# Fused attention and FFN in one kernel: activations placed at another remainder of 512 bytes than their weights

## The chip, the cores and the metric

The kernel runs on one core of one Trainium2 chip. The metric is the device time of one execution in microseconds (us), as the median of several runs; a run is from start to end of the program on that core. One more run is recorded by the hardware profiler, and that record is read below.

## What is computed

A gated linear attention with four heads over 4 sequences of 1024 tokens, added to its input and normalised, then an FFN with ternary weights, added and normalised again. Sizes: D = 256, four heads of 64 (keys) and 128 (values), FFN width 1024. All is float32.

```python
def _L0_attn_ref(x, Wq, Wk, Wv, Wg, gk_w1, gk_w2, gk_b, Wo, rms_w):
    ...
    q, k, v = x @ Wq * scale, x @ Wk, x @ Wv        # split into 4 heads
    g = log_sigmoid(x @ gk_w1 @ gk_w2 + gk_b) / 16
    # per head: S = exp(g_t) * S + k_t v_t^T ; o_t = q_t S
    o = o * rsqrt(mean(o * o) + EPS) * rms_w
    return (o * silu(x @ Wg)) @ Wo

def _L0_ffn_ref(x, w1_w, w1_s, w2_w, w2_s, h1_w, h1_s, h2_w, h2_s, w3_w, w3_s):
    h = silu(_tlin(x, w1_w, w1_s)) * _tlin(x, w2_w, w2_s)
    h = gelu(_tlin(h, h1_w, h1_s))
    h = gelu(_tlin(h, h2_w, h2_s))
    return _tlin(h, w3_w, w3_s)

x = _layernorm(x + attn(x))
x = _layernorm(x + ffn(x))
```

(The block is shortened; `_tlin(x, w, s)` is `x @ w.T * s`.)

## The kernel before

**Tiles and stages.** The 4096 tokens are cut into 8 tiles (`NT`) of 512 rows (`TOK`): 128 tokens of each of the 4 sequences. The first stage runs attention over all 8 tiles, the second the FFN over all 8 tiles. Each engine has its own program, a function under `block`, with the work of a tile written out in order and a loop over the middle tiles; engines meet in semaphores. Nothing is placed or ordered by a scheduler.

**Products in two halves.** TensorE multiplies in `float32r`, a rounded form of float32. To keep accuracy an operand is split in a rounded part (`_hi`) and the rest (`_lo`). In attention each product with x or with Wo is three matmuls (`split_product`, L400 to L409): `wa_hi` with `x_hi`, `wa_hi` with `x_lo`, `wa_lo` with `x_hi`. Feature groups (q, k and the gate) have the weights `wa_*` loaded as the stationary operand and x as the moving one; token groups (v and the output gate) have x loaded and `wa_*` moving. There are 4 feature groups and 8 token groups a tile, of 6 matmuls with 512 columns each. In the FFN the weights are ternary and need no split, so each product is two matmuls, with `h_hi` and with `h_lo` (`product`, L658 to L667): w1 and w2 (`w123r`) with `x1t_hi`/`x1t_lo`, the first hidden weight `wh1r` with `ha_hi`/`ha_lo`, the second, `wh2r`, with `hb_hi`/`hb_lo`, all with 512 moving columns. The last layer (L741) loads the activations `ha_hi`/`ha_lo`, written anew by the third layer, and moves `w3r` (a part of `w123r`), 256 columns. Before each matmul comes the load of its 128x128 weights, which can run beside the matmul ahead of it.

**Counts in the FFN.** Per tile: 64 matmuls in the first layer (8 blocks, w1 and w2, 2 chunks, hi and lo), 128 in each of the two hidden layers (8 blocks, 8 chunks, hi and lo), 64 in the last.

**Placement.** `sbuf_tensor` places tensors one behind the other in each partition of the on-chip memory, in the order in which they are asked for, each start rounded up to 32 bytes. The attention tensors (`a_`) are given free again, and the FFN's (`b_`) are placed from the same start over them. Slices of weights and activations that a matmul reads start at steps of 512 bytes or multiples of it, so all slices of one tensor have the same remainder of 512.

Remainders of 512 of the byte addresses at which operands of TensorE start:

```
tensor                          before   after
w123r (w1, w2, w3)                 128     128
wa_hi, wa_lo                       160     160
x_hi, x_lo                         160     416
gk1_a, gk1_b, gk2_s, rank          160     416
q, k, q2, att, state, vg, kt       160     416
wo_hi, wo_lo, ogt_hi, ogt_lo       448     192
x1t_hi, x1t_lo                     160     160
wh1r, wh2r                         160     160
ha_hi, ha_lo                       160     352
hb_hi, hb_lo                       160     416
```

Of the kernel before, what the change touches and what calls it, by code (L numbers as in the profile page):

```python
# [39 lines left out]
P = 128  # L40
# [45 lines left out]
def build(nc, x, xT, w_attn, w_o, gate_pack, ffn_w, const_pack, out):  # L86
    ctx = ExitStack()
    with ctx:
# [3 lines left out]
        def sb_in(scope):  # L92
            return lambda name, shape, dt=F32: scope.enter_context(nc.sbuf_tensor(name, shape, dt))
# [44 lines left out]
        a_ = sb_in(sa)  # L138

        wa_hi = a_("wa_hi", [P, KC, 6 * D], F32R)  # L140
        wa_lo = a_("wa_lo", [P, KC, 6 * D], F32R)
        xs = a_("xs", [P, KC, TOK])
        x_hi = a_("x_hi", [P, KC, TOK], F32R)
        x_lo = a_("x_lo", [P, KC, TOK], F32R)
        q = a_("q", [P, G, C])
# [52 lines left out]
        b_ = sb_in(sbs)  # L198
# [4 lines left out]
        hf = b_("hf", [P, 2, TOK])  # L203
        wh1r = b_("wh1r", [P, MC, HID], F32R)
        wh2r = b_("wh2r", [P, MC, HID], F32R)
        ha_hi = b_("ha_hi", [P, MC, TOK], F32R)
        ha_lo = b_("ha_lo", [P, MC, TOK], F32R)
        hb_hi = b_("hb_hi", [P, MC, TOK], F32R)
        hb_lo = b_("hb_lo", [P, MC, TOK], F32R)
        sbs.close()  # L210
# [1272 lines left out]
```

## Time and profile before

| | us |
|---|---|
| median of 3 runs | 1045.85 (1043.46 to 1046.87) |
| the profiled run | 1043.34 |
| its span, first to last instruction | 1041.4 |
| TensorE busy | 1017.2 (98%) |
| weight loads busy | 845.8 (81%) |
| VectorE busy | 618.7 (59%) |
| ScalarE busy | 444.1 (43%) |
| GpSimd busy | 34.1 (3%) |
| mean granted TensorE clock | 0.994 of full |

The busy time of TensorE counts a matmul from its start to its modelled end, and the next one starts well before that end, so a busy share of 98% doesn't tell how fast matmuls follow one another. For that one reads the starts in the timeline. The attention stage fills the first third of the span (up to about 385 us), the FFN the rest.

### The profile page before, as it was taken

The page shows a single profiled execution, that of the slowest core. Times are in us where ns is not written, and L with a number is a line of the kernel's source. Part 1 is how long each engine was busy: PE and PEld are TensorE (multiplying, and loading weights), DVE is VectorE, ACT ScalarE, POOL GpSimd, SP SyncE. Part 2 cuts the span into 40 slices and gives each one's busy share as a digit, 9 for nine tenths or more (in the row PEclk, how much of TensorE's full clock was granted, in tenths as well). Part 3 has the DMA queues.
Part 4 walks back from the last instruction along what each step waited for, and adds up shares of the span by engine and source line. Part 5 has one row for each costly group of instructions (what it writes and reads, how often), then busy time and mean ns, then how long its engine had stood idle before and what let it go on. Part 6 is the DMA issues. An engine that isn't in the chain of part 4 may idle for free.

```text
span 1041.4 us, 23618 instructions
## 1 busy us (share of the span) xinstructions
PE 1017.2 (98%) x9464; PEld 845.8 (81%) x9464; DVE 618.7 (59%) x1182; ACT 444.1 (43%) x726; POOL 34.1 (3%) x64
## 2 busy tenths in 40 slices
PE   8899999999999889999999999999999999999997
PEld 5678888787888778888888888888888888888886
DVE  5788888878888875346346346337336436435534
ACT  5566767666576444125116115125214313313411
POOL 2011010110101000000000000000000000000000
PEclk9999999999999999999999999999999999999999
DMA  4322231322213281000000000000000000000000
GB/s 173 106 75 81 76 123 28 124 102 76 93 58 104 94 374 82 1 1 22 0 1 20 0 0 20 0 0 0 20 0 0 20 0 0 20 0 1 21 1 21
DMA packets 17094, 50.45 MB, mean 48 GB/s; under 512 B 1184, under 2 KB 9504, under 8 KB 15648
## 3 DMA queue, kind: packets, MB, share of 16 engines
q1 hardware_dynamic: 17056, 49.90, 13.6%
q8 instruction: 30, 0.49, 0.2%
q14 instruction: 8, 0.07, 0.0%
HBM read 45.70 MB, written 15.73 MB: 59 GB/s over the span
## 4 chain that ended last, share of the span: by engine, by line
PE 91%; issue 3%; DVE 3%; DMA 2%; ACT 0%; SPq 0%; POOL 0%; DVEq 0%; POOLq 0%; ACTq 0%
PE ps L663 56%; PE ps L407 16%; PE ps L741 5%; PE ps L461 4%; PE ps L523 2%; PE ps L558 1%; PE ps L539 1%; DMA w123r<-dw 1%; PE ps L486 1%; PE ps L473 1%; PE ps L503 1%; DMA vg<-in_w_attn 1%; PE ps L567 1%; PE ps L418 1%; DVE x L1106 0%
## 5 line engine op out<-in xcount | busy, mean ns | idle before, releaser
L952 ACT ACTIVATE hf<-ps,cst 128x512 f32<-128x512 f32 x128 | 88.3, 690 | 342.1 <-PE ps L663 342.0
L663 PE MATMUL ps<-ha_hi,wh1r 128*128 128x512 f32 x512 | 200.0, 391 | 0.0
L663 PE MATMUL ps<-ha_lo,wh1r 128*128 128x512 f32 x512 | 199.3, 389 | 0.0
L663 PE MATMUL ps<-hb_lo,wh2r 128*128 128x512 f32 x512 | 199.2, 389 | 0.0
L663 PE MATMUL ps<-hb_hi,wh2r 128*128 128x512 f32 x512 | 199.2, 389 | 0.0
L1308 DVE CAST ha_hi<-hf 128x512 fp32r<-128x512 f32 x64 | 27.3, 427 | 158.3 <-ACT hf L952 158.3
L663 PEld LDWEIGHTS ps<-ha_hi,wh1r 128*128 128x128 f32 x512 | 96.1, 188 | 22.7 <-issue 1.9
L663 PEld LDWEIGHTS ps<-hb_hi,wh2r 128*128 128x128 f32 x512 | 96.1, 188 | 20.0
L663 PEld LDWEIGHTS ps<-hb_lo,wh2r 128*128 128x128 f32 x512 | 96.1, 188 | 19.9
L663 PEld LDWEIGHTS ps<-ha_lo,wh1r 128*128 128x128 f32 x512 | 96.1, 188 | 19.5
L1308 DVE CAST hb_hi<-hf 128x512 fp32r<-128x512 f32 x64 | 31.8, 498 | 126.9 <-ACT hf L952 126.9
L663 PE MATMUL ps<-x1t_hi,w123r 128*128 128x512 f32 x256 | 102.4, 400 | 2.9 <-issue 2.9
L663 PE MATMUL ps<-x1t_lo,w123r 128*128 128x512 f32 x256 | 102.1, 399 | 0.0
L1310 DVE TENSOR_TENSOR ha_lo<-hf,ha_hi 128x512 fp32r<-128x512 f32 x128 | 88.1, 688 | 3.3
L1337 DVE SCALAR_TENSOR_TENSOR hf<-ps,cst,sil 128x512 f32<-128x512 f32 x64 | 47.5, 750 | 40.1 <-ACT sil L971 39.4
L461 PEld LDWEIGHTS ps<-q,k 64*64 64x64 f32 x3072 | 50.5, 136 | 17.6 <-issue 16.9
L741 PE MATMUL ps<-w123r,ha_hi 128*128 128x256 f32 x256 | 61.7, 284 | 0.3 <-DVE ha_lo L1310 0.3
L741 PE MATMUL ps<-w123r,ha_lo 128*128 128x256 f32 x256 | 61.0, 281 | 0.0
L971 ACT ACTIVATE sil<-ps,cst 128x512 f32<-128x512 f32 x64 | 43.4, 687 | 40.9 <-PE ps L663 40.7
L663 PEld LDWEIGHTS ps<-x1t_hi,w123r 128*128 128x128 f32 x256 | 48.6, 190 | 14.4 <-issue 3.1
L461 PE MATMUL ps<-q,k 64*64 64x32 f32 x3072 | 55.1, 221 | 4.5 <-issue 1.9
L663 PEld LDWEIGHTS ps<-x1t_lo,w123r 128*128 128x128 f32 x256 | 48.6, 190 | 11.3
(135 smaller groups left out, 1689.4 us busy)
## 6 DMA issues: line engine op xcount, KB each, us to landing
stage<-in_ffn_w SPq DMA_DIRECT2D x32, 352.0 KB, 3.1
dw<-in_ffn_w SPq DMA_DIRECT2D x8, 1408.0 KB, 7.1
xs<-in_xT SPq DMA_DIRECT2D x8, 512.0 KB, 3.9
xtok<-in_x SPq DMA_DIRECT2D x8, 512.0 KB, 3.8
wh1r<-dw SPq DMA_DIRECT2D x1, 4096.0 KB, 12.3
wh2r<-dw SPq DMA_DIRECT2D x1, 4096.0 KB, 21.6
out<-x SPq DMA_DIRECT2D x7, 512.0 KB, 2.9
w123r<-dw SPq DMA_DIRECT2D x1, 3072.0 KB, 11.7
```

The costliest lines, as they stand in the source:

```text
L407: last = nc.tensor.matmul(dst, a, b, start=i == 0, stop=i == n - 1)
L418: nc.tensor.matmul(ps[:, bank, :], gk1_a[:, c, :], x_hi[:, c, :], start=c == 0, stop=False)
L461: last = nc.tensor.matmul(ps[sub(c), bank_lev[l][par], g * (SUB // 2):(g + 1) * (SUB // 2)], k[head(par), g, sub(c)], right, start=True, s ...
L473: last = nc.tensor.matmul(ps[sub(c), bank_d[par], g * SUB:(g + 1) * SUB], k[head(par), g, sub(c)], q[head(par), g, sub(c)], start=True, st ...
L523: last = nc.tensor.matmul(ps[sub(c), bank, cols], att[sub(c), par, g, :], v[sub(c), b, h * HV:(h + 1) * HV], start=b % 2 == 0 and h < 2, s ...
L663: last = nc.tensor.matmul(dst, as_is(w[:, c, m * P:(m + 1) * P]), as_is(half[:, c, :]), start=c == 0 and half is h_hi, stop=c == n - 1 and ...
L741: mm = nc.tensor.matmul(ps[:, 4 + b % 2, 0:D], as_is(half[:, c, b * C:(b + 1) * C]), as_is(w3r[:, c, :]), start=i == 0, stop=i == 2 * MC - 1)
L952: nc.scalar.activation(hf[:, m % 2, :], ps[:, m % 4, :], ACT.Gelu, scale=scales[:, layer + 1, m:m + 1]).then_inc(gelu_done, 1)
L971: nc.scalar.activation(sil[:, m % 2, :], ps[:, pair_1[m % 3], :], ACT.Silu, scale=scales[:, 0, m:m + 1]).then_inc(sil_done, 1)
L1308: nc.vector.tensor_copy(hi[:, m, :], hf[:, m % 2, :]).then_inc(hi23_ready, 1)
L1310: nc.vector.tensor_tensor(dst[:, m, :], hf[:, m % 2, :], hi[:, m, :].bitcast(F32), ALU.subtract).then_inc(lo_ready, 1)
L1337: nc.vector.scalar_tensor_tensor(hf[:, m % 2, :], ps[:, pair_1[m % 3] + 1, :], scales[:, 1, m:m + 1], sil[:, m % 2, :], ALU.mult, ALU.mult ...
```

## The change

Three tensors that nobody reads or writes are placed between others, as gaps: 256 bytes ahead of `x_hi`, 192 bytes ahead of `ha_hi` and 64 more ahead of `hb_hi`. They move what lies behind them, as the table above shows; the last byte in use stays within the memory. Each engine's instructions, waits and their order stay the same, and so do the transfers; only addresses differ.

Distances of activations to the weights they meet, as remainders of 512: x to `wa` from 0 to 256, `ha` to `wh1r` from 0 to 192, `hb` to `wh2r` from 0 to 256, `ha` to `w3r` from 32 to 224. `x1t` stays 32 behind `w123r`. `rank` and gk2, `ogt` and `wo`, and the operands of the scan move together and keep distance 0. x and gk1 move together as well.

```diff
@@ -140,6 +140,7 @@
         wa_hi = a_("wa_hi", [P, KC, 6 * D], F32R)
         wa_lo = a_("wa_lo", [P, KC, 6 * D], F32R)
         xs = a_("xs", [P, KC, TOK])
+        a_("apart_x", [P, 64])
         x_hi = a_("x_hi", [P, KC, TOK], F32R)
         x_lo = a_("x_lo", [P, KC, TOK], F32R)
         q = a_("q", [P, G, C])
@@ -203,8 +204,10 @@
         hf = b_("hf", [P, 2, TOK])
         wh1r = b_("wh1r", [P, MC, HID], F32R)
         wh2r = b_("wh2r", [P, MC, HID], F32R)
+        b_("apart_a", [P, 48])
         ha_hi = b_("ha_hi", [P, MC, TOK], F32R)
         ha_lo = b_("ha_lo", [P, MC, TOK], F32R)
+        b_("apart_b", [P, 16])
         hb_hi = b_("hb_hi", [P, MC, TOK], F32R)
         hb_lo = b_("hb_lo", [P, MC, TOK], F32R)
         sbs.close()
```

## Rows read from the trace of the kernel before

**Rows 1.** The page: busy times, chain shares, groups (count, busy, mean ns).

```profile
PE 1017.2 (98%) x9464; PEld 845.8 (81%) x9464; DVE 618.7 (59%) x1182; ACT 444.1 (43%) x726; POOL 34.1 (3%) x64
...
PE ps L663 56%; PE ps L407 16%; PE ps L741 5%; PE ps L461 4%; PE ps L523 2%; PE ps L558 1%; PE ps L539 1%; DMA w123r<-dw 1%; PE ps L486 1%; PE ps L473 1%; PE ps L503 1%; DMA vg<-in_w_attn 1%; PE ps L567 1%; PE ps L418 1%; DVE x L1106 0%
...
L663 PE MATMUL ps<-ha_hi,wh1r 128*128 128x512 f32 x512 | 200.0, 391 | 0.0
L663 PE MATMUL ps<-ha_lo,wh1r 128*128 128x512 f32 x512 | 199.3, 389 | 0.0
L663 PE MATMUL ps<-hb_lo,wh2r 128*128 128x512 f32 x512 | 199.2, 389 | 0.0
L663 PE MATMUL ps<-hb_hi,wh2r 128*128 128x512 f32 x512 | 199.2, 389 | 0.0
...
L663 PE MATMUL ps<-x1t_hi,w123r 128*128 128x512 f32 x256 | 102.4, 400 | 2.9 <-issue 2.9
L663 PE MATMUL ps<-x1t_lo,w123r 128*128 128x512 f32 x256 | 102.1, 399 | 0.0
```

**Rows 2.** The chain that ended last, by time: start us, us, what.

```profile
162.38 2.75 PE ps L407 x12
...
456.84 7.57 PE ps L741 x64
464.41 73.15 PE ps L663 x320
```

**Rows 3.** Timeline, first hidden layer of tile 1: start us, us, engine, line, operands.

```profile
500.22 0.39 PE L663 MATMUL ps<-ha_hi,wh1r 128*128 128x512 f32 x1
500.22 0.19 PEld L663 LDWEIGHTS ps<-ha_lo,wh1r 128*128 128x128 f32 x1
...
507.92 0.39 PE L663 MATMUL ps<-ha_hi,wh1r 128*128 128x512 f32 x1
```

**Rows 4.** Timeline, first and last matmul of the first layer of tile 1.

```profile
464.25 0.39 PE L663 MATMUL ps<-x1t_hi,w123r 128*128 128x512 f32 x1
...
478.95 0.40 PE L663 MATMUL ps<-x1t_lo,w123r 128*128 128x512 f32 x1
```

**Rows 5.** Timeline, attention stage: groups with x, and loads behind them.

```profile
140.26 0.40 PE L407 MATMUL ps<-x_hi,wa_lo 128*128 128x512 f32 x1
...
140.59 0.98 PEld L539 LDWEIGHTS ps<-state,q 64*64 64x64 f32 x32 [0.37 <-issue]
...
142.32 0.40 PE L407 MATMUL ps<-x_hi,wa_lo 128*128 128x512 f32 x1
...
143.02 0.39 PE L407 MATMUL ps<-x_hi,wa_lo 128*128 128x512 f32 x1
...
143.34 0.21 PEld L558 LDWEIGHTS ps<-vg,kt 64*64 64x64 f32 x8 [0.36 <-issue]
...
163.83 0.39 PE L407 MATMUL ps<-wa_lo,x_hi 128*128 128x512 f32 x1
...
164.74 0.39 PE L407 MATMUL ps<-wa_hi,x_lo 128*128 128x512 f32 x1
```

**Rows 6.** Timeline, attention's output projection, 256 columns, seven matmuls.

```profile
168.22 0.28 PE L407 MATMUL ps<-wo_hi,ogt_lo 128*128 128x256 f32 x1
...
168.94 0.28 PE L407 MATMUL ps<-wo_hi,ogt_lo 128*128 128x256 f32 x1
```

**Rows 7.** Busy time from 12 to 15 us; the granted clock is behind the engines.

```profile
12.00:15.00 3.00, 3.00 (x9) 2.32 (x8) 1.25 (x2) 2.90 (x4) 0.00 (x0) 0.50 0.78 314
```

**Rows 8.** Timeline of the start of the kernel, seven matmuls at that clock.

```profile
11.83 0.63 PE L407 MATMUL ps<-x_lo,wa_hi 128*128 128x512 f32 x1
...
14.39 0.63 PE L407 MATMUL ps<-x_lo,wa_hi 128*128 128x512 f32 x1
```

**Rows 9.** Groups from 140.2 to 140.5 and 142.98 to 143.3 us: busy, mean ns.

```profile
L407 PE MATMUL ps<-x_hi,wa_lo 128*128 128x512 f32 x1 | 0.4, 397 | 0.0
...
L407 PE MATMUL ps<-x_hi,wa_lo 128*128 128x512 f32 x1 | 0.4, 387 | 0.0
```

## The prediction

> **What bounds the kernel now.** First the shares of busy time: TensorE is busy for 98% of the span, VectorE for 59%, ScalarE for 43%, and the DMA engines do nearly nothing in the second half [rows 1]. Then the chain that ended last: 91% of it is TensorE, 56% of it the one line L663, the product of the three wide FFN layers [rows 1]. In order of time that chain is seven equal laps: 320 matmuls of L663 in 73.15 us without a gap, then 64 of L741 in 7.57 us [rows 2]. So nothing but TensorE's own step from one matmul to the next sets the second half. In the first half the chain is TensorE too, in pieces of 12 and 18 matmuls of L407 [rows 2]. What an edit is worth is therefore read from the distance between two starts, not from busy time: ends overlap, a hidden matmul "takes" 0.39 us and the next starts 0.227 us after it.
>
> **The steps by layer.** Hidden layers, where activations and weights have the same remainder: starts at 500.22 and 507.92 us with 34 steps between them, (507.92 - 500.22) / 34 = 0.2265, so 0.2267 within the rounding [rows 3]. First layer, where the activations stand 32 bytes behind the weights: 464.25 to 478.95 with 63 steps, 0.2333 us [rows 4]. These two make up the lap: 64 x 0.2333 + 256 x 0.2267 = 14.93 + 58.03 = 72.96 of 73.15 us. Last layer (256 columns): 7.57 / 64 = 0.1183 us [rows 2], with the activations as weights, 32 bytes from w3. Attention's groups with x, equal remainders: 0.227 us once a group is long enough (163.83 to 164.74, four steps), but 0.233 in the first six (142.32 to 143.02, three steps) [rows 5]; I take 0.231 as their mean. Output projection, 256 columns, equal remainders: 168.22 to 168.94, six steps of 0.120 [rows 6].
>
> **What is there to be won.** At the start of the kernel the granted clock is 0.50 (1.2 GHz) [rows 7], and matmuls of 512 columns follow each other every 0.427 us (11.83 to 14.39, six steps) [rows 8], which is 512 columns at 1.2 GHz and nothing over, with equal remainders. Half of that, 0.2133 us, is the step at 2.4 GHz without any surplus. So the hidden layers carry a surplus of 13.4 ns in each step, the first layer one of 20, attention about 18. The question is how much of it is a collision with the weight load, which starts with the matmul before its own (500.22 for both, 0.19 us) [rows 3].
>
> The trace has matmuls with no weight load beside them: the last of a group, after which the queue turns to another kind of product. One starts at 140.26 with the next load at 140.59, another at 143.02 with the next load at 143.34 [rows 5]; they took 397 and 387 ns [rows 9]. Others that I looked at are close to the one or the other. With a load beside them, the hidden ones took 389 on average in three of the four groups, and 391 in the fourth [rows 1]. So a matmul alone is at best 2 ns shorter than a hidden one and at worst 8 ns longer: most of the surplus is there without a collision. That is the row by which I size the gain.
>
> **The change part by part.** It adds no instruction, no wait and no transfer: three gaps in the memory map. ScalarE's, VectorE's and the DMAs' work keeps its length, and none of the moved starts leaves its alignment to 64 bytes. No queue is passed by anything.
> - Layers two and three: 2 x 128 matmuls in each of 8 tiles, 2048 in all. Bounds of the new step: from below 0.2133, no surplus [rows 8], from above 0.2333, the only wide matmuls with unlike remainders [rows 4]. In us over the kernel: -27.4 to +13.5. I take -1.0 ns each, between nothing and the 2 ns of the lone matmul: -2.0 us. All of it is on the path, since the lap has no idle time.
> - Attention's x against its weights: 4 x 6 + 8 x 6 = 72 matmuls in each of 8 tiles, 576 in all. From 0.231 to 0.2133 or 0.2333: -10.2 to +1.3 us. I take 2 ns each, -1.2 us: the groups run between 0.227 and 0.233, and without the load they would be nearer the lower. Some of it could be lost again where TensorE then waits for VectorE between levels; TensorE's chain has 91%, so I leave all of it in.
> - Last layer, 512 matmuls of 256 columns. Its activations, here loaded as weights, go from 32 bytes off w3 to 224. Today it steps in 0.1183, where equal remainders give 0.120 [rows 2, 6] and no surplus would be 0.1067. From -6.0 to +0.8 us; I take -1.5 ns each, -0.8 us.
> - Everything else (first layer, output projection, the scan's products, whose operands move together) keeps its distances: 0.
>
> Sum: -2.0 - 1.2 - 0.8 = -4.0 us. Against the profiled run's own time, 1043.34 us (span 1041.4 and 1.9 around it), that is 1039.3. The median of the three runs shown is 2.5 us above the profiled one, so on it: 1045.85 - 4.0 = 1041.9, and I say 1042.
>
> The row shows a step of 0.2267 us under equal remainders and 0.2333 under unlike ones. The Trainium skill, in TensorE: Matmul & The Clock Gate, section Step-by-step: what each phase is for, says that loading the next tile's weights "doesn't steal SBUF read bandwidth from the running matmul", as the two have read ports of their own. By that rule the change would be worth nothing, 1045.9. The trace speaks for it in the lone matmuls and against it in the difference between the two layers; hence rival 3 below has a chance of its own.
>
> **Rivals.**
> 1. *The far place is worse than the same place.* The only wide matmuls that have unlike remainders are the slower ones: 0.2333 against 0.2267 [rows 3, 4]. Their matmuls also take 399 and 400 ns where the hidden ones take 389 [rows 1]. The hidden layers may owe their even step, the same for hundreds of matmuls, to the equal start of load and stream, and attention's groups step in 0.233 first and fall into it only late in a group of twelve [rows 5]. If the new distance loses that even step, hidden matmuls come in both kinds, of 387 and 397 ns, as the lone ones do [rows 9]: a mean step of 0.230 to 0.2333, +3.3 to +6.6 ns x 2048 = +7 to +13.5 us, with attention +1: 1054 to 1061. Place: L663's second and third layer. It decides as soon as the mean step there is over 0.2267 + 4.0/2048 = 0.2287, where my gains are eaten. Against it: the last layer, 32 bytes off with the roles changed, steps better than the equal one (0.1183 to 0.120) [rows 2, 6], so distance as such doesn't hurt.
> 2. *The surplus is the collision.* Then the far place frees half to all of 13.4 ns in 2048 matmuls and of 18 in 576: -13.7 - 5.2 = -19 at the half, -27.4 - 10.4 = -38 in full: 1027 to 1008. For it: the surplus is zero at half the clock with the same placement, and two layers of the same shape differ only in their placement and in the length of their sums. Against it: lone matmuls have it as well [rows 9].
> 3. *Nothing changes.* Load and stream don't meet at all, the difference between the layers comes from the shorter sums of the first one (4 matmuls to a bank where the hidden have 16), and the time stays at 1045.9, within 1 us.
>
> **How the numbers follow.** My forecast (-4, with -9 to 0 as its own range: -9 is the lone matmul's 2 ns in 2048 and 4 ns in the 576 and the 512, 0 is no gain anywhere) has a chance of 0.38: 1037 to 1046. Rival 1 has 0.30, rival 2 0.15, rival 3 0.17. The range of 8 in 10 must reach into rivals 1 and 2: 1018 to 1060 leaves out most of rival 2 and a little of rival 1's end. A measurement of this kernel can tell 0.3%, 3.1 us, from no change. Faster by more than that: 0.62 of my forecast's cases (0.24), nearly all of rival 2 (0.15) and a stray part of rival 3 (0.01) make 0.40. Slower: rival 1 without its mildest cases (0.29) and a stray part of the others (0.03) make 0.32. Within: 0.28.
>
> **What would show it.** In the profile after, the lap of 320 matmuls of L663 in the chain: 72.9 us by the forecast, 73.15 by rival 3, 74.0 to 74.8 by rival 1, 71.4 or less by rival 2. The mean duration of the four hidden groups: 388, 389, 392 to 397, 383 or less. First layer: 399 and 400 as before, or else something other than placement differs. In attention, the group of 12 that took 2.75 us [rows 2] and whether the first steps of a group are shorter. The last layer: 7.47 us a lap where it was 7.57. I am wrong if the hidden step is over 0.2287 or under 0.2240 us, or if the time goes with waits of TensorE that weren't there.

## The result: 0.5% slower, and the profile after

| | before | after |
|---|---|---|
| median, us | 1045.75 (12 runs) | 1051.13 (12 runs) |
| ratio, 95% interval | | 1.0053 (1.0038 to 1.0067) |
| span of the profiled execution, us | 1041.4 | 1051.8 |

The change costs 5.5 us (0.0053 x 1045.75). The lines of kernel.py behind the first gap are one later, those behind the FFN's gaps three later: L663 is now L666, L741 is L744, L407 is L410.

The page after, groups of L666 with count, busy time and mean ns; they answer to [rows 1]:

```profile
L666 PE MATMUL ps<-ha_lo,wh1r 128*128 128x512 f32 x512 | 203.2, 397 | 0.0
L666 PE MATMUL ps<-ha_hi,wh1r 128*128 128x512 f32 x512 | 202.5, 395 | 0.0
L666 PE MATMUL ps<-hb_lo,wh2r 128*128 128x512 f32 x512 | 199.5, 390 | 0.0
L666 PE MATMUL ps<-hb_hi,wh2r 128*128 128x512 f32 x512 | 199.5, 390 | 0.0
...
L666 PE MATMUL ps<-x1t_hi,w123r 128*128 128x512 f32 x256 | 102.8, 401 | 3.3 <-issue 3.3
```

The two hidden layers, alike before, have parted. The first one (ha, 192 bytes off) went from 389 to 391 ns up to 395 to 397, near the first layer's 401; the second (hb, 256 bytes off) is where it was.

The chain that ended last, after, by time (start us, us, what), against [rows 2]:

```profile
462.25 7.47 PE ps L744 x64
469.72 73.98 PE ps L666 x320
```

A lap is one tile's part of this chain. Its 320 wide matmuls take 73.98 us where they took 73.15, and its 64 of the last layer 7.47 where they took 7.57. Over eight tiles that is 8 x (0.83 - 0.10) = 5.8 us, which is the measured 5.5 within its interval (4.0 to 7.0).

The timeline after, first in the first hidden layer, then in the second (start us, us, engine, line), against [rows 3]:

```profile
490.24 0.39 PE L666 MATMUL ps<-ha_hi,wh1r 128*128 128x512 f32 x1
...
514.03 0.39 PE L666 MATMUL ps<-ha_hi,wh1r 128*128 128x512 f32 x1
...
519.96 0.39 PE L666 MATMUL ps<-hb_hi,wh2r 128*128 128x512 f32 x1
...
539.91 0.39 PE L666 MATMUL ps<-hb_hi,wh2r 128*128 128x512 f32 x1
```

There are 102 steps between the first two starts, (514.03 - 490.24) / 102 = 0.2332 us, and 88 between the other two, (539.91 - 519.96) / 88 = 0.2267. TensorE doesn't wait in either: the step itself has grown in one layer. From the starts in the whole trace come these mean steps between neighbours of the same product. Steps over 300 ns (160 ns for 256 columns) are left out, as they hold a wait or half the clock:

| mean step, ns | ha | hb | first layer | last layer | attention's x | output projection |
|---|---|---|---|---|---|---|
| before | 227.1 | 226.7 | 233.4 | 118.4 | 230.8 | 119.1 |
| after | 233.3 | 226.8 | 233.3 | 116.8 | 230.6 | 119.2 |

The span of the profiled run grew by 10.4 us, more than the medians. The FFN starts 4.6 us later in this profile, as the two chains show, before and after:

```profile
372.77 7.37 PE ps L663 x24
```

```profile
377.38 2.99 PE ps L666 x7
```

The profiles speak against this part being the change's. From 36 to 52 us, in the attention stage, the granted TensorE clock (the number ahead of the last two) differs between the two profiles:

```profile
36.00:52.00 16.00, 12.66 (x230) 10.02 (x234) 9.40 (x16) 11.01 (x14) 0.00 (x0) 0.89 0.45 148
```

```profile
36.00:52.00 16.00, 12.62 (x207) 10.00 (x208) 8.17 (x16) 10.23 (x14) 0.00 (x0) 0.68 0.44 148
```

The second is the changed kernel. From 39.8 to 50.0 us its clock was 0.50 (1.2 GHz), after a stretch of 3.4 us in which TensorE, with waits, was busy for 1.9. In 16 us that is a shortfall of 5.1 us of full clock against 1.8. Over all profiles the dip goes with a late FFN and not with a placement. The share from 36 to 52 us was 0.68 in the changed kernel and in e1, e3 and e7 below, whose FFN starts at 375.1 to 377.5 us. It was 0.89 or 1.00 in the five others, whose FFN starts at 371.9 to 374.5. x is where it was in e1 and e7, and it is moved in e4, which has no dip. The same shows in the scatter between runs of one kernel: the changed one took 1047.2 and 1047.6 us with a mean granted clock of 0.997, and 1053.4 and 1053.6 with 0.991. At 0.997 a run of the kernel before took 1042.3, so the loss stands at equal clock too.

### The profile page after: what moved, and what is told of

Read it like the earlier page. It is cut to its first block, busy times and chain, and to the rows that moved or that the text cites. A ratio compares the mean times of both kernels' runs of the same rounds, so it can differ in the third digit from the quotient of the medians.

```text
span 1051.8 us, 23618 instructions
## 1 busy us (share of the span) xinstructions
PE 1025.6 (98%) x9464; PEld 848.3 (81%) x9464; DVE 617.9 (59%) x1182; ACT 444.0 (42%) x726; POOL 34.0 (3%) x64
## 4 chain that ended last, share of the span: by engine, by line
PE 90%; issue 4%; DVE 3%; DMA 2%; ACT 0%; SPq 0%; POOL 0%; DVEq 0%; POOLq 0%; ACTq 0%
PE ps L666 56%; PE ps L410 16%; PE ps L744 5%; PE ps L464 4%; PE ps L526 2%; PE ps L561 1%; PE ps L542 1%; DMA w123r<-dw 1%; PE ps L489 1%; PE ps L476 1%; PE ps L506 1%; DMA vg<-in_w_attn 1%; PE ps L570 1%; DVE x L1109 0%; DVE rounded L1193 0%
## 5 line engine op out<-in xcount | busy, mean ns | idle before, releaser
L666 PE MATMUL ps<-ha_lo,wh1r 128*128 128x512 f32 x512 | 203.2, 397 | 0.0
L666 PE MATMUL ps<-ha_hi,wh1r 128*128 128x512 f32 x512 | 202.5, 395 | 0.0
L666 PE MATMUL ps<-hb_lo,wh2r 128*128 128x512 f32 x512 | 199.5, 390 | 0.0
L666 PE MATMUL ps<-hb_hi,wh2r 128*128 128x512 f32 x512 | 199.5, 390 | 0.0
L666 PEld LDWEIGHTS ps<-ha_hi,wh1r 128*128 128x128 f32 x512 | 96.3, 188 | 24.6 <-issue 1.9
L666 PEld LDWEIGHTS ps<-ha_lo,wh1r 128*128 128x128 f32 x512 | 96.5, 188 | 23.1
L666 PEld LDWEIGHTS ps<-hb_hi,wh2r 128*128 128x128 f32 x512 | 96.1, 188 | 20.2
L666 PEld LDWEIGHTS ps<-hb_lo,wh2r 128*128 128x128 f32 x512 | 96.2, 188 | 19.9
L666 PE MATMUL ps<-x1t_hi,w123r 128*128 128x512 f32 x256 | 102.8, 401 | 3.3 <-issue 3.3
L666 PE MATMUL ps<-x1t_lo,w123r 128*128 128x512 f32 x256 | 101.9, 398 | 0.0
L744 PE MATMUL ps<-w123r,ha_hi 128*128 128x256 f32 x256 | 60.9, 283 | 0.3 <-DVE ha_lo L1313 0.3
L666 PEld LDWEIGHTS ps<-x1t_hi,w123r 128*128 128x128 f32 x256 | 48.6, 190 | 15.0 <-issue 3.5
L744 PE MATMUL ps<-w123r,ha_lo 128*128 128x256 f32 x256 | 60.2, 279 | 0.0
L666 PEld LDWEIGHTS ps<-x1t_lo,w123r 128*128 128x128 f32 x256 | 48.6, 190 | 11.0
```

The source lines that it names most:

```text
L666: last = nc.tensor.matmul(dst, as_is(w[:, c, m * P:(m + 1) * P]), as_is(half[:, c, :]), start=c == 0 and half is h_hi, stop=c == n - 1 and ...
L744: mm = nc.tensor.matmul(ps[:, 4 + b % 2, 0:D], as_is(half[:, c, b * C:(b + 1) * C]), as_is(w3r[:, c, :]), start=i == 0, stop=i == 2 * MC - 1)
```

## The experiments

**The theories.** 1: the step of a stream of matmuls is a function of the distance between weights and moving operand, and the place that the change gave to ha is a bad one. 2: the surplus of the step is a collision of near places, and vanishes with distance. 3: something else than the distance (the place of all tensors, the other engines, the length of sums).

**One part at a time.** Three kernels, each with one of the changed distances. e1 has ha at 192 and hb and x at distance 0:

```diff
+        b_("apart_a", [P, 48])
         ha_hi = b_("ha_hi", [P, MC, TOK], F32R)
         ha_lo = b_("ha_lo", [P, MC, TOK], F32R)
+        b_("apart_b", [P, 80])
         hb_hi = b_("hb_hi", [P, MC, TOK], F32R)
```

> Only ha_hi and ha_lo are moved, by 192 bytes against wh1r; hb goes back to distance 0 to wh2r (320 bytes of gap ahead of it), x stays at 0. Theory 1: the first hidden layer steps in 0.2333 instead of 0.2267 us, 1024 x 6.65 ns = +6.8 us, and the last layer gives back 512 x 1.6 ns = -0.8 us: ratio 1.0057. Theory 3 (the place of all tensors together): ratio 1.000, and the slow layer is not this one.

e2 has hb at 256:

```diff
+        b_("apart_b", [P, 64])
         hb_hi = b_("hb_hi", [P, MC, TOK], F32R)
```

> Only hb_hi and hb_lo are moved, by 256 bytes against wh2r. Theory 1: the step stays at 0.2267 to 0.2268 us, ratio 1.000 (at most +0.1 us). Theory 2: 1024 matmuls step in 0.220 or less, ratio 0.993. Theory 3: ratio over 1.003.

e3 has x at 256:

```diff
+        a_("apart_x", [P, 64])
         x_hi = a_("x_hi", [P, KC, TOK], F32R)
```

> Only attention's x (and all that lies behind it) is moved, by 256 bytes. Theory 1: mean step inside the groups 230.8 before and 230.6 after, 576 x 0.2 ns, ratio 1.000. If the 4.6 us by which the FFN started later in the profiled run of the changed kernel are the change's: ratio 1.004, and the FFN starts at 377 instead of 373 us.

| | median, us | ratio, 95% interval |
|---|---|---|
| before, beside them | 1045.72 | |
| e1, ha alone | 1051.62 | 1.0057 (1.0039 to 1.0075) |
| e2, hb alone | 1045.26 | 0.9998 (0.9983 to 1.0013) |
| e3, x alone | 1045.40 | 0.9993 (0.9979 to 1.0006) |

The whole of the loss is in ha. The chain of e1, by time:

```profile
462.36 7.47 PE ps L743 x64
469.83 73.96 PE ps L665 x320
```

Its two laps are those of the changed kernel within 0.02 us. hb and x, both at 256, change nothing that these runs can tell.

**A map of the distances.** A kernel of its own leaves out attention and FFN. TensorE runs one stream of matmuls after the other, and each stream is a case. Operands are slices of one tensor, so each distance can be set. The tensor holds zeros. The body of a case (`w0` and `m0` are the columns of the case's first weights and first moving operand, and the rest of the kernel is left out here):

```python
w = w0 + (i // 2 % 16) * WS
m = m0 + (i % 2) * 1024
g = i % 16
last = nc.tensor.matmul(ps[:, i // 16 % 4, 0:cols], buf[:, w:w + P], buf[:, m:m + cols],
                        start=g == 0, stop=g == 15)
```

> A kernel that leaves all of the computation out: it copies its input to its output, and beside that TensorE alone runs, one case after the other, 48 matmuls in the split form of the FFN (weights of 128 columns, moving operand of 512 or 256), with the moving operand at a chosen distance from the weights as remainder of 512: 0 to 496 in steps of 16 for 512 columns, 0 to 480 in steps of 32 for 256 columns, and four cases of 512 columns at other remainders of the weights. Four small matmuls stand between cases. Theory 1 (the step follows the distance, whatever the other engines do): 0.2267 us at 0 and 256, 0.2333 us at 32 and at 192, and the same for the same distance at other remainders of the weights. Theory 2 (the surplus is a collision of places that lie close): longest near 0, shortest near 256 and at most 0.220 there. Theory 3 (the step of the changed layer comes from other engines' accesses, or from its place in the kernel): the same step in all cases, 0.2267 or less.

The chain of the map kernel, by time. Each line is one case of 48 matmuls. The first four are the distances 32, 192, 240 and 256 with 512 columns, the last two are 0 and 192 with 256 columns:

```profile
38.30 11.20 PE ps L53 x48
...
158.86 11.20 PE ps L53 x48
...
195.19 11.34 PE ps L53 x48
...
207.42 10.90 PE ps L53 x48
```

```profile
400.34 5.75 PE ps L53 x48
...
439.86 5.46 PE ps L53 x48
```

11.20 / 48 = 0.2333 us at 32 and at 192, 11.34 / 48 = 0.236 at 240, 10.90 / 48 = 0.227 at 256; with 256 columns 0.120 at 0 and 0.114 at 192. The distance is counted from the loaded operand to the moving one. Settled steps, the mean of the last 24 of each case, in ns:

| distance, bytes | 0 | 32 | 64 | 96 | 128 | 160 | 192 | 224 | 240 |
|---|---|---|---|---|---|---|---|---|---|
| 512 columns | 226.7 | 233.3 | 228.9 | 233.3 | 233.3 | 234.2 | 233.3 | 233.3 | 236.7 |
| 256 columns | 120.0 | 116.7 | 117.8 | 120.0 | 118.7 | 118.8 | 113.3 | 118.3 | |

The table for 256 to 496 is the same again, case for case within 0.1 ns: the period is 256 bytes, not 512. The operands' own places don't count, only the distance. With weights at 128, 352 and 416 instead of 160 the distances 32, 0, 64 (written as -192) and 0 gave 233.3, 226.7, 228.9 and 226.7. Theory 2 falls: with 512 columns no place is better than distance 0, and 128, the farthest, costs as much as 32. Theory 3 falls too: VectorE and ScalarE have no work here, the DMAs are done after the first cases, and the steps are those of the full kernel.

**Is it the load of the weights?** A second map has distances in steps of 4 bytes and then smaller loads. Of its edit, the line that narrows them to `wide` columns:

```diff
-                        last = nc.tensor.matmul(ps[:, i // 16 % 4, 0:cols], buf[:, w:w + P], buf[:, m:m + cols],
+                        last = nc.tensor.matmul(ps[0:wide, i // 20 % 4, 0:cols], buf[:, w:w + wide], buf[:, m:m + cols],
```

> As the first map, leaving all of the computation out: 40 matmuls a case, 512 moving columns, distances 0 to 252 in steps of 4 bytes, and then loads of 64, 32 and 8 columns of weights at distances 0, 32 and 192. If the surplus comes from the weight load beside the matmul, it shrinks with the load: about half, a quarter and nothing at 64, 32 and 8 columns, down to 0.2133 to 0.216 us. If it is the matmul's own, as the lone matmuls suggested, it stays at 0.224 or more with 8 columns. Finer distances: a step under 0.2267 somewhere, or none.

Its chain, cases of 40 matmuls. First 128 columns of weights at distances 116 and 120, then 8 columns at distances 0 and 32:

```profile
309.99 9.59 PE ps L53 x40
...
320.47 9.37 PE ps L53 x40
```

```profile
728.74 9.09 PE ps L53 x40
...
738.71 9.27 PE ps L53 x40
```

9.59 / 40 = 0.240 us is the longest step found (also at 132 and 244), and four bytes further it is 0.234. The shortest stays 0.2267, which is found at 0 and again at 28, 60, 92, 156, 188 and 252. The direction counts too: 4 bytes give 236.7 ns, 252 give 226.7.

With 8 columns of weights the recorded load takes 89 ns instead of 189 (the output then has 8 rows instead of 128), and the step is 226.7 ns at distance 0 and 231.7 at 32 and at 192. With 64 and 32 columns it is 230.0 to 233.3. So the surplus over 213.3 ns doesn't shrink with the load: the second case of the expectation came true, 0.224 or more. That makes it not yet the matmul's own: the width of the load still shifts the step by up to 5 ns (226.7, 230.0, 231.7, 226.7 for 128, 64, 32 and 8 columns at distance 0), and so does the distance to a load of 8 columns.

**The same change with 256 for 192.** e4 differs from the change in the distance of ha alone: 64 columns of gap ahead of ha for 48, and none ahead of hb, which therefore stays where the change put it. Against the kernel before, behind the gap ahead of x:

```diff
+        b_("apart_a", [P, 64])
         ha_hi = b_("ha_hi", [P, MC, TOK], F32R)
```

> The change with one number altered: ha stands 256 bytes off wh1r, not 192 (and hb and x 256 as in the change). By the map of distances, whose steps repeat every 256 bytes, 256 is the same as 0 for every product: hidden layers 0.2267 us, last layer 0.118, ratio 1.000. If the loss of the changed kernel came from the tensors' being moved at all: ratio 1.005 as there.

1046.05 us against 1046.31 beside it, ratio 1.0007 (0.9994 to 1.0020). Its ha steps in 227.1 ns. That the tensors are moved at all costs nothing that these runs can tell; 192 instead of 256 is the loss.

**Another number, forecast from the map.** e7 puts both hidden layers' activations at 160:

```diff
+        b_("apart_a", [P, 40])
         ha_hi = b_("ha_hi", [P, MC, TOK], F32R)
```

> Both hidden layers' activations stand 160 bytes off their weights, nothing else is moved. The map gives 0.2342 us for a distance of 160, so 2048 x (234.2 - 226.7) ns = +15.4 us, and the last layer (weights ha, moving operand w3r at distance 64 of 256) 0.1178 against 0.1184, -0.3 us: 1061 us, ratio 1.0144. If the distance only matters in the first hidden layer: +7.7 us, ratio 1.007.

1059.53 us against 1045.38 beside it, ratio 1.0127 (1.0105 to 1.0149): slower by 13.3 us where 15.1 were expected, which is inside the interval (11.0 to 15.6). Its chain:

```profile
468.79 75.03 PE ps L664 x320
```

Against 73.15 that is 1.88 us a lap. The steps are 234.2 and 234.3 ns for the two layers and 117.8 for the last, each as in the map.

**The first layer.** e5 takes the distance of 32 out of the first layer and leaves the other distances as before:

```diff
+        b_("apart_1", [P, 56])
         x1t_hi = b_("x1t_hi", [P, KC, TOK], F32R)
...
+        b_("apart_w", [P, 72])
         wh1r = b_("wh1r", [P, MC, HID], F32R)
```

> The kernel before with x1t moved to distance 0 from w1 and w2 (it stood at 32); all other pairs keep their distance. By the map: the first layer steps in 0.2267 instead of 0.2333 us, 512 x 6.65 ns = -3.4 us, ratio 0.9967. If the first layer is slower because its sums are shorter (4 matmuls to a bank, rival 3 of the prediction): 0.2333 as before, ratio 1.000.

1042.47 us against 1046.31 beside it, ratio 0.9965 (0.9950 to 0.9981). The first layer steps in 227.5 ns. Its chain:

```profile
626.92 72.82 PE ps L665 x320
```

A lap is 0.33 us shorter than in [rows 2]. So the first layer was slow for its placement, not for its short sums. The page's group means (397 and 395 ns, which were 400 and 399) show less of it. They hold the first tile's matmuls at 1.2 GHz too, of which this profile has more. Without those over 420 ns the mean fell from 395.0 to 389.8.

**Pairs of places.** A third map moves every second moving operand (the place of `_lo`) on its own, and takes 256 columns in steps of 4 bytes. The line that moves it:

```diff
-                        m = m0 + (i % 2) * 1024
+                        m = m0 + (i % 2) * (1024 + apart // 4)
```

> As the maps before, leaving all of the computation out. 512 columns: the first of two moving operands (the place of the hi part) at distance 0, 64, 192 or 28 from the weights, the second (lo) 0 to 240 bytes further in steps of 16. If each matmul's step depends on its own distance alone, the mean of a case is about the mean of the two single steps and no case is under 0.2267; if a pair can lock in another way, some case lies under it. Then 256 columns, distances 0 to 252 in steps of 4: a step under 0.1133 (found at 192), or none.

No case of 512 columns is under 226.7 ns, none of 256 under 113.3 (at 192 and at 112). The longest of 256 columns is 126.7, at 8. But the step isn't the mean of two single steps. Hi at 0 with lo 192 bytes further, the case below, steps in 226.7 ns, though 192 alone gives 233.3; hi at 0 with lo at 240 steps in 240.0, though 240 alone gives 236.7.

```profile
136.18 9.09 PE ps L53 x40
```

Whatever sets the step depends on more than one matmul and its own weights.

**All distances by the map.** e6 has 0 for all FFN products of 512 columns and 192, from weights to moving operand, for those of 256:

```diff
+        a_("apart_o", [P, 16])
         ogt_hi = a_("ogt_hi", [P, H, P], F32R)
...
+        b_("apart_1", [P, 56])
         x1t_hi = b_("x1t_hi", [P, KC, TOK], F32R)
...
+        b_("apart_w", [P, 16])
         wh1r = b_("wh1r", [P, MC, HID], F32R)
```

> All distances set by the map: 0 for the products of 512 columns (x1t now too), and 192 from weights to moving operand for those of 256 columns (w3 against ha, wo against ogt), which the map gives 0.1133 us. First layer -3.4 us, last layer 512 x (0.1184 - 0.1133) = -2.6 us, output projection 384 x (0.1194 - 0.1133) = -2.3 us if attention's chain passes it on: 1037.4 to 1039.7 us, ratio 0.992 to 0.994. If the map does not carry over to TensorE beside busy VectorE and ScalarE: 1.000.

1040.35 us against 1046.31 beside it, ratio 0.9940 (0.9919 to 0.9961): faster than both kernels. The ratio is at the mild end of the 0.992 to 0.994 that I expected, and the time misses 1037.4 to 1039.7. Its chain:

```profile
620.28 7.27 PE ps L744 x64
627.55 72.81 PE ps L666 x320
```

The lap of the last layer is 7.27 us where it was 7.57. Steps, in ns: first layer 227.4, last layer 113.9, output projection 115.9. The projection missed its 113.3, as its groups of 12 are short: their second to fifth steps are 118 to 116 ns on average, and the later ones 115. The map's cases have 48. By the steps the gain is 512 x 6.0 + 512 x 4.5 + 384 x 3.2 ns = 3.1 + 2.3 + 1.2 = 6.6 us, and 6.3 were measured.

## Why the prediction was wrong

I forecast 1042 us, 4 us faster; it came to 1051.13, 5.5 us slower. The wide range held it, but neither the way nor the cause of my forecast was right. Rival 1 came nearest, on one of its two layers.

- **What bounds the kernel**: right. The result is in the step of L663 and L741; no wait of TensorE took part in it, and the counts (1024, 1024, 512) turned steps into the measured time.
- **Hidden layers, "I take -1.0 ns each"**: the step that failed. Measured were +6.2 ns for ha and +0.1 for hb, so +6.5 us where I had -2.0. I had priced the far place by the matmuls with no load beside them, as if the surplus were in part a collision that distance takes away. The map shows that it isn't: a far place is one more place, with a step of its own, and with 512 columns most places are worse than 0.
- **The row by which I sized it** couldn't carry this. It was two matmuls whose durations, 397 and 387 ns, are 10 ns apart, to read off a gain of 1 or 2. And a duration here ends at a modelled end. In the trace after, ha's steps alternate between about 231 and 236 ns, and the recorded durations go with them, 393 to 394 and 398 to 399: in a stream the duration says again what the step to the next start says. The row that showed an unlike placement in this form, [rows 4] against [rows 3], gave 0.2333. I had it as the upper bound and gave it to a rival. That ha got just this number is luck: 32 and 192 share it in the map, and 64, 112 and 240 give 228.9, 231.1 and 236.7.
- **Which tensors move at all**: I counted distances as remainders of 512. The map's period is 256, so for hb and x the move by 256 bytes was no move, and their terms (half of the -2.0, and -1.2) had nothing to come from. Nor did it help that distances stay multiples of 64 bytes: 0, 64, 128 and 192 step in 226.7, 228.9, 233.3 and 233.3.
- **Attention's x, "I take 2 ns each"**: too much. 230.8 became 230.6 ns, and e3 shows no difference in time. What lies over 0.2267 comes from the beginnings of short groups: in the trace before, behind a first step of over 300 ns that isn't in the mean, the next four are 233, 233, 232 and 230 ns on average, and the tenth 227.5.
- **Last layer, "-1.5 ns each"**: the size was right, -1.6 ns, and 7.47 us a lap as forecast. It was luck. No row told the new place from the old; by the map it is 118.3 to 116.7 (from ha to w3 the distance went from 224 to 32), in a field from 113.3 to 126.7.
- **Rival 1**: the sign was right, and so was the step of the layer it hit (+6.2 ns a matmul within its +3.3 to +6.6, a lap of 73.98 us at the edge of its 74.0 to 74.8, the mean step of both layers 0.2300, over the 0.2287 from which it decides). As it said, the layer lost its even step. Three things it had wrong. It isn't the far place that is worse, as 256 is as good as 0. The durations aren't a mix of 387 and 397 ns. And it took both layers and attention together, so its 1054 to 1061 us lies above the measured time. Nothing in the trace of before could tell 192 from 256.
- **Rival 2**: fell; no place in the maps takes the surplus away, the shortest step is 226.7.
- **Rival 3**: fell with the result, and its reason with e5, which made the first layer's short sums step like the long ones. Its rule from the Trainium skill, in TensorE: Matmul & The Clock Gate, section Step-by-step: what each phase is for, is that loading weights "doesn't steal SBUF read bandwidth from the running matmul". A load of 8 columns leaves the step at distance 0 at 226.7 ns, as one of 128 does, and that agrees. That the placement is then free doesn't follow, and the measurement decides: 160 bytes cost 13 us here.

## What to carry to other kernels

Where a profile shows one engine stepping without gaps, compare the step between starts of like matmuls in different layers; two levels for the same shape ask for a cause, and here 7 ns in 227 were the placement. Don't reason about near and far: map the distance in a kernel of its own, with both operands' form and column count as in the real one. Long streams of the real kernel followed the map within 0.8 ns; attention's short groups didn't, and stayed 2.6 to 4.1 ns above it. Such a map takes one run, and it gave a version 0.6% faster.

## What the runs showed that I had not expected

- The step of float32r matmuls of 512 columns depends on the distance between weights and moving operand with a period of 256 bytes, and places 4 bytes apart already differ: from 226.7 to 240.0 ns. At 2.4 GHz that is 544 to 576 cycles for 512 columns, and 233.3 ns, the most frequent step, is 560: the three lie 16 cycles apart. Other places give values between.
- A mean step of 233.3 ns isn't always one step. In ha at 192 they alternate (about 231 and 236 ns in the trace after); at 0 they settle on one value.
- The same distance is good for one width and not for the other: 192 is 6.7 ns worse than 0 with 512 columns, and 6.7 ns better with 256.
- A load of 8 columns of weights leaves a surplus of 13 to 18 ns, and a distance of 32 still costs 5.

What stays open is where the surplus over one column per cycle comes from, and why the distance sets it. The runs give the map, not the mechanism behind it. No run moved the weights of neighbouring matmuls apart, and none changed the place of the output.
